# Slot chunks of 3, 4 and 3 tiles with one set of result banks, and sums gathered behind the scatter

**Profile.** How to read it: one execution, slowest core, us unless ns; L and a number is a source line. 1 busy time by engine, 2 the same in 40 slices (tenths; PEclk the granted TensorE clock), 3 DMA queues, 4 the chain that set the end, 5 groups by cost and what they waited for, 6 DMA issues and landing times.

```text
span 1096.2 us, 21094 instructions
## 1 busy us (share of the span) xinstructions
PE 1022.1 (93%) x7922; PEld 992.3 (91%) x7922; DVE 777.3 (71%) x2326; ACT 414.0 (38%) x830; POOL 649.4 (59%) x638
## 2 busy tenths in 40 slices
PE   5959999999999999599999999579999999999996
PEld 4849999999999999489999999569999999999996
DVE  7895877777777777455666655677777787787874
ACT  5623222222223222167777776422223222222221
POOL 5217777667776675344444444267766766777754
PEclk9858999999999999889999999679999999999998
DMA  8646334344343321430101111154443343432210
GB/s 269 197 140 133 110 117 113 112 108 112 112 115 111 91 78 60 132 119 25 41 33 40 40 39 40 58 114 123 120 110 98 92 130 111 117 98 76 66 56 23
DMA packets 73748, 106.40 MB, mean 97 GB/s; under 512 B 21918, under 2 KB 54690, under 8 KB 73584
## 3 DMA queue, kind: packets, MB, share of 16 engines
q0 software_dynamic: 23680, 56.62, 18.7%
q1 hardware_dynamic: 49968, 48.45, 14.7%
HBM read 81.98 MB, written 37.95 MB: 109 GB/s over the span
## 4 chain that ended last, share of the span: by engine, by line
PE 86%; DVE 7%; issue 2%; POOL 2%; ACT 1%; DMA 1%; POOLq 0%; SPq 0%; DVEq 0%
PE bank L589 41%; PE bank L602 20%; PE bank L682 8%; PE bank L695 7%; PE bank L571 3%; PE bank L534 2%; PE bank L555 1%; PE bank L525 1%; POOL slots L399 1%; PE bank L667 1%; DVE idx L952 1%; DVE stats L933 1%; PE bank L704 1%; DVE slots L976 0%; POOL slots L383 0%
## 5 line engine op out<-in xcount | busy, mean ns | idle before, releaser
L589 PE MATMUL bank<-xT,w_hl 128*128 128x256 f32 x3840 | 521.9, 286 | 2.9 <-DVE xT L1055 2.9
L589 PEld LDWEIGHTS bank<-xT,w_hl 128*128 128x128 f32 x3840 | 485.5, 193 | 3.7 <-DVE xT L1055 3.7
L821 ACT ACTIVATE act<-bank 128x256 f32<-128x256 f32 x320 | 122.6, 383 | 523.3 <-PE bank L589 523.3
L602 PE MATMUL bank<-w_hl,m_ring 128*128 128x256 f32 x1920 | 282.9, 283 | 0.9 <-DVE m_ring L1110 0.9
L602 PEld LDWEIGHTS bank<-w_hl,m_ring 128*128 128x128 f32 x1920 | 253.1, 192 | 2.0 <-DVE m_ring L1110 1.7
L1106 DVE TENSOR_TENSOR act<-act,bank 128x256 f32<-128x256 f32 x320 | 133.6, 418 | 138.7 <-ACT act L821 136.3
L391 POOL DMA_INDIRECT slots<-normed_tokens,rows_in x144 | 146.4, 1016 | 45.2 <-issue 37.3
L1110 DVE TENSOR_TENSOR m_ring<-act,m_ring 128x256 fp32r<-128x256 f32 x320 | 136.6, 427 | 10.9
L501 POOL TENSOR_TENSOR sqsum<-sqsum,sq 128x512 f32<-128x512 f32 x56 | 74.3, 1326 | 107.7 <-ACT sq L893 107.5
L416 POOL DMA_INDIRECT token_sums<-slots,rows_out x80 | 88.4, 1105 | 48.3 <-DVE slots L1127 24.9
L1108 DVE CAST m_ring<-act 128x256 fp32r<-128x256 f32 x320 | 108.2, 338 | 11.0
(11 more groups left out here) (134 smaller groups left out, 966.1 us busy)
## 6 DMA issues: line engine op xcount, KB each, us to landing
normed_tokens<-xn SPq DMA_DIRECT2D x16, 516.0 KB, 3.8
w_raw<-in_L_ffn_W_in SPq DMA_DIRECT2D x32, 256.0 KB, 3.2
w_raw<-in_L_ffn_W_in SPq DMA_DIRECT2D x16, 384.0 KB, 3.3
w_raw<-in_L_ffn_W_out SPq DMA_DIRECT2D x16, 384.0 KB, 3.2
x<-in_L_attn_inputs SPq DMA_DIRECT2D x8, 512.0 KB, 7.9
out_x<-x SPq DMA_DIRECT2D x8, 512.0 KB, 2.9
x<-token_sums SPq DMA_DIRECT2D x7, 512.0 KB, 7.2
slots<-normed_tokens,rows_in POOLq DMA_INDIRECT x160, 3.5
```

Of the source, the lines that this page charges most:

```text
L589: mm = nc.tensor.matmul(bank[s % 4][:, half * SW:(half + 1) * SW], w_in_hl[:, (q // CPE) % 2, a, kt, f0:f0 + P], xT[:, q % 2, c, kt, 0:SW] ...
L602: mm = nc.tensor.matmul(bank[4 + q % 2][:, sl * D:(sl + 1) * D], m_ring[:, s % 4, a, sl * P:(sl + 1) * P], w_out_hl[:, q // CPE, c, ft, :] ...
L821: nc.scalar.activation(m_act[:, s % 4, :], bank[s % 4][:, 0:SW], ACT.Gelu).then_inc(gelu_done, 1)
```

**Timings so far.**

| what | value |
|---|---|
| median time | 1097.53 us |
| profiled execution, its span | 1098.02 us, 1096.2 us |
| TensorE busy | 1022.1 us (93%) |
| VectorE, GpSimd, ScalarE busy | 777.3, 649.4, 414.0 us |
| chain that ended last | TensorE 86%, VectorE 7%, issue 2%, GpSimd 2% |
| one VectorE operation on 128x256: gating L1106, cast L1108, low part L1110 | 418, 338, 427 ns |
| adding one tile of results, VectorE L1127 | 475 ns |
| splitting 128x512 of weights, VectorE L1243 | 691 ns |
| one scatter on GpSimd, L416 in either layer | 1105 and 1081 ns |
| one gather of sums, L407 in either layer | 1043 and 1041 ns |
| one gather of slots, L391 | 1016 ns |

**Reference program.**

```python
x = x + 0.5 * _L0_ffn_ref(_layernorm(x), Wg, W_in, W_out)
x = x + _L0_attn_ref(_layernorm(x), key_param_tokens, value_param_tokens)
x = x + 0.5 * _L0_ffn_ref(_layernorm(x), Wg, W_in, W_out)

# _L0_ffn_ref, per expert
inp = buf[:, :C]                                   # C = 1280 slots gathered by token
hid = jnp.einsum('ech,ehf->ecf', inp, W_in)        # h = 256, f = 2 * 512
a, g = jnp.split(hid, 2, axis=-1)
hid = jax.nn.gelu(a, approximate=False) * g
out_e = jnp.einsum('ecf,efh->ech', hid, W_out)
y = (gathered * gates[..., None]).sum(axis=1)      # rows go back to their tokens
```

**Patch.** The five chunks become three, of 3, 4 and 3 tiles. Both halves of a first product get a bank each (banks 0 to 3, two steps deep), the result of a chunk takes banks 4 and 5 together, the same ones for every chunk, and the transposes take banks 6 and 7. Two chunks are gathered ahead of a layer instead of four. A later chunk's slots are gathered three chunks on, into the buffer whose gates have just been picked; a chunk's sums are gathered after the scatter of the chunk ahead of it. The attention's values are loaded and split after the first layer's experts instead of within them.

```diff
-SW = 256
-IN_BUFS = 5
+TILES = (3, 4, 3)
+OFF = (0, 3, 7)
+AHEAD = 2
-CPE = CAP // SW
+CPE = len(TILES)
...
                 def pair(i, last):
                     for q in range(PAIR):
                         b, j = divmod(q, CPE)
-                        if not (last and q + 4 >= PAIR):
-                            load_slots(i, q + 4)
-                        if j == 0:
-                            all_stored_before(i, q)
-                            load_sums(i, q)
-                        if j < CPE - 1:
-                            if j:
-                                rows_free(i, q + 1)
-                            load_sums(i, q + 1)
-                        pool.wait_ge(result_added, i * PAIR + (layer * LAYER_CHUNKS + q + 3))
+                        chunk = i * PAIR + (layer * LAYER_CHUNKS + q)
+                        if not (last and q + CPE >= PAIR):
+                            pool.wait_ge(gate_picked, chunk + 1)
+                            load_slots(i, q + CPE)
+                        pool.wait_ge(result_added, chunk + 3)
                         store_sums(i, q)
+                        if not (last and q + 1 == PAIR):
+                            n, p = (i, q + 1) if q + 1 < PAIR else (i + 1, 0)
+                            if p % CPE == 0:
+                                all_stored_before(n, p)
+                            else:
+                                rows_free(n, p)
+                            load_sums(n, p)
...
-                for q in range(4):
+                for q in range(AHEAD):
                     load_first(q)
...
-                pool.wait_ge(gates_added, 16 * (layer + 1))
                 if layer == 1:
                     pool.wait_ge(sums_stored, 16 * CH)
+                all_stored_before(0, 0)
+                load_sums(0, 0)
+                pool.wait_ge(gates_added, 16 * (layer + 1))
+                load_slots(0, 2)
...
                 def back(i, s):
...
-                    if ft == 0:
-                        pe.wait_ge(result_added, i * PAIR + (layer * LAYER_CHUNKS + q + 1))
-                    for sl in range(SL):
+                    for sl in range(TILES[q % CPE]):
+                        if ft == 0 and sl == 0 and chunk:
+                            pe.wait_ge(pair_added, chunk)
+                        if ft == 0 and sl == 2 and chunk:
+                            pe.wait_ge(result_added, chunk + 2)
...
                 def add_result(i, q):
...
+                    for sl in range(nt):
+                        if sl == 0:
+                            dve.wait_ge(second_half, chunk + 1)
+                        if sl == 2:
+                            dve.wait_ge(second_done, chunk + 1)
                         ins = nc.vector.scalar_tensor_tensor(
-                            sum_rows[q % 2][:, sl, :], bank[4 + q % 2][:, sl * D:(sl + 1) * D], slot_gate[:, q % 2, sl:sl + 1],
+                            sum_rows[q % 2][:, sl, :], bank[4 + sl // 2][:, (sl % 2) * D:(sl % 2 + 1) * D], slot_gate[:, q % 2, sl:sl + 1],
                             sum_rows[q % 2][:, sl, :], ALU.mult, ALU.add)
+                        if sl == 1:
+                            ins.then_inc(pair_added, 1)
                     ins.then_inc(result_added, 1)
 
                 def back(i, s):
 
-                    for q in range(PAIR):
-                        if s == q * FT + (FT + 1 if q % CPE == 0 else FT - 1):
-                            add_result(i, q)
+                    q, ft = divmod(s, FT)
+                    if ft == FT - 1:
+                        add_result(i, q)
```

More of the change, by code:

```diff
@@ L37 @@
 STEPS = PAIR * FT
+SPLIT_STEPS = {2: 0, 4: 1, 6: 2, 8: 3}
+PAIR_SLOTS = 16 * sum(TILES)
 LAYER_STEPS = NPAIR * STEPS
@@ L97, in macaron_kernel @@
         sqsum = sb("sqsum", [P, 2, CW])
-        slots = sb("slots", [P, IN_BUFS * SL * DR + 2 * SL * D])
+        slots = sb("slots", [P, ST_E * DR + 2 * MAX_SL * D])
         pcol = sb("pcol", [P, 1])
@@ L143, in macaron_kernel @@
         bank = [ctx.enter_context(nc.psum_tensor(f"bank{i}", [P, 512], F32)) for i in range(8)]
-        rows = slots[:, 0:IN_BUFS * SL * DR].rearrange("p (a d) -> p a d", d=DR)
-        io = slots[:, IN_BUFS * SL * DR:].rearrange("p (a d) -> p a d", d=D)
+        rows = slots[:, 0:ST_E * DR].rearrange("p (a d) -> p a d", d=DR)
+        io = slots[:, ST_E * DR:].rearrange("p (a d) -> p a d", d=D)
         marks_b = slots[:].bitcast(BF16)[:, 0:MARKS * MARK_COLS].rearrange("p (m n) -> p m n", m=MARKS)
@@ L161, in macaron_kernel @@
         keep = sq[:, 1, 3 * ST_ALL + 3 * T:3 * ST_ALL + 5 * T].rearrange("p (k t) -> p k t", k=K)
-        slot_in = [rows[:, SL * b:SL * (b + 1), :] for b in range(IN_BUFS)]
-        sum_rows = [io[:, SL * b:SL * (b + 1), :] for b in range(2)]
-        val_raw = (act[:, 2:ACTS, :].rearrange("p a (s d) -> p (a s) d", d=D), sqsum[:].rearrange("p a (s d) -> p (a s) d", d=D))
+        slot_in = [rows[:, OFF[j]:OFF[j] + TILES[j], :] for j in range(CPE)]
+        sum_rows = [io[:, MAX_SL * b:MAX_SL * (b + 1), :] for b in range(2)]
+        val_raw = w_raw[:, 0:ST * D].rearrange("p (s d) -> p s d", s=ST)
         w_flat = w_hl[:].rearrange("p b h n -> p (b h n)")
@@ L172, in macaron_kernel, with xT_of, m_of, width @@
         TP, RT = bank[6], bank[7]
+        val_flat = val[:].rearrange("p h s d -> p (h s d)")
+        def xT_of(q, h):
+            if q % 2 == 0:
+                return xT[:, h, :, :]
+            return val_flat[:, h * KT * CW:(h + 1) * KT * CW].rearrange("p (k n) -> p k n", k=KT)
+        def m_of(s, h):
+            return m_ring[:, s % 3, h, :] if s % 3 < 2 else val_flat[:, (2 * KT + h) * CW:(2 * KT + h + 1) * CW]
+        def width(q):
+            return TILES[q % CPE] * P
+        def rows_before(q):
+            return 16 * sum(TILES[p % CPE] for p in range(q % 2, q, 2))
         x_loaded = [sem(f"x_loaded{c}") for c in range(CH)]
@@ L189, in macaron_kernel @@
         gate_masked, gate_picked = sem("gate_masked"), sem("gate_picked")
-        gate_loaded = [sem(f"gate_loaded{q}") for q in range(4)]
+        gate_loaded = [sem(f"gate_loaded{q}") for q in range(AHEAD)]
         x_back = [sem(f"x_back{c}") for c in range(CH)]
@@ L199, in macaron_kernel @@
         w_hi, w_split = sem("w_hi"), sem("w_split")
-        slot_loaded = [sem(f"slot_loaded{b}") for b in range(IN_BUFS)]
+        slot_loaded = [sem(f"slot_loaded{j}") for j in range(CPE)]
         slot_stored = [sem(f"slot_stored{b}") for b in range(2)]
@@ L287, in add_gates @@
                     sp.wait_ge(xn_stored[b], 16 * (CH // XN + (layer * CH // 2 if b >= 2 else 0)))
[L288 to L289 removed]
+                for q in range(AHEAD):
+                    sp.wait_ge(slot_loaded[q], 16 * TILES[q] * (layer * 2 * NPAIR + 1))
                 sp.dma_start(gates_v, half_gate[:]).then_inc(gates_added, 16)
@@ L379, in load_first @@
                 def load_first(q):
-                    for s in range(SL):
-                        n = q * SL + s
+                    for s in range(TILES[q]):
+                        n = OFF[q] + s
                         nc.gpsimd.indirect_dma_start(
@@ L403, in load_sums @@
                 def load_sums(i, q):
-                    for s in range(SL):
-                        col = (2 * i + q // CPE) * ST_E + q % CPE * SL + s
+                    for s in range(TILES[q % CPE]):
+                        col = (2 * i + q // CPE) * ST_E + OFF[q % CPE] + s
                         nc.gpsimd.indirect_dma_start(
@@ L421, in rows_free @@
                 def rows_free(i, q):
-                    pool.wait_ge(slot_stored[q % 2], i * (32 * PAIR // 2) + 32 * (layer * LAYER_CHUNKS // 2 + q // 2 + 1))
+                    pool.wait_ge(slot_stored[q % 2], i * PAIR_SLOTS + (layer * NPAIR * PAIR_SLOTS + 32 + rows_before(q)))
                 def all_stored_before(i, q):
@@ L453, in experts @@
                 pool.wait_ge(gates_stored, 16 * (layer + 1))
-                for q in range(4):
-                    pool.wait_ge(slot_loaded[q], 32 * (layer * 2 * NPAIR + 1))
+                for q in range(AHEAD):
+                    pool.wait_ge(slot_loaded[q], 16 * TILES[q] * (layer * 2 * NPAIR + 1))
                     load_gates(q)
-                pool.wait_ge(gates_added, 16 * (layer + 1))
                 if layer == 1:
                     pool.wait_ge(sums_stored, 16 * CH)
+                all_stored_before(0, 0)
+                load_sums(0, 0)
+                pool.wait_ge(gates_added, 16 * (layer + 1))
+                load_slots(0, 2)
                 for i in range(NPAIR - 1):
@@ L565, in slot_transposes @@
                     chunk = i * PAIR + (layer * LAYER_CHUNKS + q)
-                    pe.wait_ge(slot_loaded[q % IN_BUFS], i * (32 * PAIR // IN_BUFS) + 32 * (layer * LAYER_CHUNKS // IN_BUFS + q // IN_BUFS + 1))
-                    if not isinstance(chunk, int) or chunk:
-                        pe.wait_ge(xT_ready, chunk)
+                    j = q % CPE
```

(74 more changed lines are left out.)

89 lines of the change are left out of this document (45 added, 44 removed).

**Predicted.** The prediction took TensorE to bound the experts, with nothing gained from wider chunks. It added 10 us at layer ends and 13 us of waits to 1097.5, about 1120 us, between 1100 and 1145.

**After the run.** The kernel now needs 3.3% more time.

The changed kernel takes 1133.88 us (median of 4 runs, 1131.85 to 1135.83) against 1097.51 us: ratio 1.0333, interval 1.0318 to 1.0347, so 36 us slower. The profiled execution has a span of 1131.6 us, 35.4 us above the one before.

What follows compares the result with a forecast made beforehand.

Steps and rivals of the forecast that it cites:

- The first step: TensorE in the experts: 256-column and 512-column matmuls cost the same per column, so an expert stays at about 45 us.
- every late sum between experts showing in full at 2.4 us: Between experts, the upper case: late sums cost 2.4 us per expert, giving some 1145 us.
- A third gather delays a layer's start by 1.4 us: Layer start: the first chunk needs a third gather on GpSimd, so TensorE starts about 1.4 us later.
- The third chunk's slots come 2.7 us late: Layer start: slots gathered behind 7 gates and 3 sums make the transposes wait an estimated 2.7 us.
- The end of a layer costs 0.8 us: Layer end: one more scatter, less a shorter add, costs about 0.8 us.
- 0.8 us of wait per expert between chunks, 13 us: TensorE waits for VectorE's adds into the shared result banks: 0.8 us per expert, 13 us over 16 experts.
- the two named reasons: Between chunks: VectorE does gating and the next slots' low parts first; sums come behind the scatter, about 14.4 us.
- The chain worked out for these sums: Between experts: result added, scatters issued and landed, sums gathered and landed, about 14.4 us against a chunk's 13.5 us.
- The sum of 23 us: Whole kernel: 10 us at the starts and ends of two layers plus 13 us of TensorE wait over 16 experts.

**Why the prediction was right on the direction and low on the size.**

The forecast was slower, 1120 us within 1100 to 1145; 1133.9 us was measured. The direction and the places were right. The first step, that wider matmuls save nothing, was wrong, and two terms were far too small; these errors partly cancel, so that the time fell inside the range is in part luck. The range's upper end also stood on another cost, every late sum between experts showing in full at 2.4 us, and in the changed kernel VectorE waited for such sums at 3 changes of expert only, 2.4 us in all. The main cause of the slowdown is work that now comes late in GpSimd's and VectorE's order, in three places of similar weight, none of which alone is the 36 us:

- The third chunk's slots at the start of a layer. With three chunks gathered ahead, the changed kernel took 1115.3 us instead of 1133.9.
- The adds at the end of a chunk, which hold the only set of result banks. With two VectorE operations of the next chunk moved one step later it took 1116.8 us.
- The last chunk's sums, gathered behind four scatters. With the sums gathered ahead within an expert it took 1122.3 us.

Singly these give back 18.6, 17.1 and 11.6 us, 47 in all. That is more than the 36.4 lost, and the 16.6 us that the wider matmuls save at the same time leave room for it. With all three places changed at once, the third chunk's slots by an order that still leaves TensorE waiting 3.7 and 4.9 us for them, the kernel took 1104.3 us, 0.6% above the kernel before on the same chip. The last 6 us were not taken apart by a run, and three chunks ahead were not tried together with the other two.

Step by step:

- **A column costs the same in wide chunks, so TensorE gets nothing back: wrong.** It rested on six matmuls of 512 columns of the attention in 1.44 us, at 624.38 us of the profile before, against twelve of 256 in 1.44. These six were the first behind a stall. The chain before has the next six of 512 columns (L682) a group further on:

```profile
625.83 1.43 PE bank L695 x12
627.26 1.39 PE bank L682 x6
```

  That is 1.39 us, 232 ns each, against 120 ns for one of 256 columns. After the change twelve of 512 took 2.75 us, so by a line through the two a matmul has a fixed part of about 10.8 ns, and with 2304 first-product matmuls instead of 3840 some 16.6 us are saved, an estimate. The Trainium skill's page "TensorE: Matmul & The Clock Gate", section "Back-to-back issue gap", gives N / 2.4 + 2.5 ns for a warm isolated matmul; by that, an estimate, 1536 matmuls less would save 3.8 us. The rows here show more than four times that for float32 operands with a weight load ahead of each matmul; the two differ, and the measurement decides.
- **A third gather delays a layer's start by 1.4 us: right.** TensorE's wait there went from 6.3 us to 7.6 in the first layer and 7.7 in the second.
- **The third chunk's slots come 2.7 us late: mis-sized.** The 2.7 was an estimate without a working. The waits were 6.76 and 6.22 us: behind seven gates and three sums the last of the third chunk's gathers started 16.4 us after the first of the gates, and TensorE could start 3.45 us after that. The slow matmuls behind the waits, about 2 us more per layer, were not in the sum. The granted clock fell while TensorE sat idle and averaged 0.64 over the next 5.2 us. The Trainium skill's page "TensorE: Matmul & The Clock Gate", section "What's actually happening", says that an idle TensorE drops to 1.2 GHz and that activity releases it; the trace agrees: 1.00 before the wait, 0.64 after it, then 1.00 again.
- **The end of a layer costs 0.8 us, one scatter more less a shorter add: mis-sized, the largest miss among the terms of the sum.** It cost 7.9 and 6.8 us. The sum had the last scatter, but not the last chunk's own sums: I worked out the chain of scatters, landing and gathers for the change of experts only, and not for the last chunk, where TensorE has little more than second products left and runs out before the sums arrive. In both layers the last adds waited 6.4 us for them. With the sums gathered ahead the ends cost 1.5 and 1.3 us more than before the change.
- **0.8 us of wait per expert between chunks, 13 us: the right place, somewhat low.** Moving VectorE's two operations gave 17.1 us back, 1.1 per expert. The larger part was one of the two named reasons, VectorE's order of work ahead of the adds. The other, sums that come late between experts, held VectorE up at 3 changes of expert only (1.4 us at most); with its two operations moved, they did at nine. The chain worked out for these sums added its own terms to 14.4 us where they give 13.9; against the 13.5 us of a chunk that is a matter of tenths.

The sum of 23 us thus lacked about 13 us at the ends (14.7 measured against 1.6) and 12 at the starts (17.0 against 5.4), had about 4 too little between chunks, and missed a gain of 16.6 us; with these it is about 35, against the 36.4 measured.

**What to carry to other kernels.**

Coarser chunks with one set of result banks buy a few per cent per matmul (229 ns for 512 columns against 240 for two of 256), but every queue that feeds them now issues more in one go, and what stands last in it arrives later by all of that; follow the last item of the first chunks and of the last chunk, not only the steady loop. Removing one late step can uncover the next: late sums held VectorE up at three changes of expert, and at nine once its own order no longer did. When an order of issue is changed, work out its latency once for the loop, once for the start and once for the end, since in the end nothing is left to hide it. Take a matmul's cost from its second or third group in a row, not from one right behind a stall.

**What the runs showed of the hardware.**

- A float32 matmul with its own 128x128 weight load cost 120 ns at 256 columns, 173 ns at 384 (2.08 us for 12) and 229 ns at 512, all at a granted clock of 1.00; a line through the first and the last has 0.426 ns per column and 10.8 ns fixed.
- A wait of 6.2 to 6.8 us cost TensorE about 2 us more afterwards: the granted clock averaged 0.64 over the 5.2 us behind it, and twelve matmuls of 512 columns took 4.16 us where the next twelve took 2.91.
- The view of waits missed about half of the time that TensorE lost to VectorE's adds: 7.6 us less were shown and 16.5 us were gained in the experts, since short waits hide under the modelled end of the matmuls ahead (2.25 us after the start for twelve that issue in 2.08). Starts compared with starts showed 20.7 us with VectorE's operations in the changed kernel's order and 5.8 with two of them moved.
- With the third chunk's slots moved ahead, 32 KB of gates, written as 8-byte pieces into the token rows behind loads of weights, let GpSimd wait until 101.88 us though they were issued at 92.31 us. Whether the small pieces or the loads ahead make it so long was not tried.
